# State-space layer with quantised FFN: time steps taken in pairs, with A squared and joined output matrices

**Profiler page.** One profiled execution on the slowest core, in us unless ns is written; L12 is line 12 of the kernel. 1 busy time (PEld: TensorE's weight loads), 2 busy tenths in 40 slices (PEclk: granted clock), 3 DMA queues, 4 the chain that ended last, 5 costly groups with the idle time before them and its releaser, 6 DMA issues.

```text
span 1628.4 us, 33744 instructions
## 1 busy us (share of the span) xinstructions
PE 1582.4 (97%) x10100; PEld 1482.7 (91%) x10100; DVE 1259.0 (77%) x3093; ACT 853.5 (52%) x1734; POOL 816.6 (50%) x1317
## 2 busy tenths in 40 slices
PE   7999999999869999999999999999999999999997
PEld 6888888888768999999999999999999999999996
DVE  2456556444349998988989889898898988989886
ACT  3444444444124555655556555565555655556554
POOL 0000000000036677777777777777777777777763
PEclk9999999999679999999999999999999999999999
DMA  5111111110000101001010010100101001010000
GB/s 136 40 39 42 48 39 52 39 39 13 18 20 17 33 26 32 29 29 32 26 32 29 29 32 26 32 29 29 32 26 32 30 28 32 26 32 29 29 26 24
DMA packets 57532, 54.24 MB, mean 33 GB/s; under 512 B 5286, under 2 KB 57254, under 8 KB 57510
## 3 DMA queue, kind: packets, MB, share of 16 engines
q1 hardware_dynamic: 56822, 53.82, 11.0%
q10 hardware_dynamic: 688, 0.13, 0.1%
HBM read 37.16 MB, written 16.78 MB: 33 GB/s over the span
## 4 chain that ended last, share of the span: by engine, by line
PE 67%; DVE 2%; POOL 1%; ACT 1%; issue 0%; POOLq 0%; DVEq 0%; ACTq 0%
PE bank L950 29%; PE bank L1029 14%; PE bank L992 7%; PE bank L1011 7%; PE bank L941 7%; PE bank L1003 3%; PE bank L1032 2%; DVE h L1160 0%; DVE h L122 0%; DVE h_amax L1167 0%; DVE h L1114 0%; DVE h_q L127 0%; ACT h_q L1072 0%; POOL rstd L929 0%; POOL h_q L908 0%
## 5 line engine op out<-in xcount | busy, mean ns | idle before, releaser
L950 PE MATMUL bank<-guT_hi,xT_hi 128*128 128x352 f32 x1024 | 363.7, 355 | 0.0
L950 PE MATMUL bank<-guT_hi,xT_lo 128*128 128x352 f32 x1024 | 330.1, 322 | 0.0
L950 PE MATMUL bank<-guT_lo,xT_hi 128*128 128x352 f32 x1024 | 329.6, 322 | 0.0
L874 POOL MEMSET eps<- 128x2 f32 x1 | 0.1, 100 | 461.3 <-POOLq L537 461.3
L950 PEld LDWEIGHTS bank<-guT_hi,xT_hi 128*128 128x128 f32 x1024 | 193.3, 189 | 3.2
L950 PEld LDWEIGHTS bank<-guT_lo,xT_hi 128*128 128x128 f32 x1024 | 193.1, 189 | 3.4
L950 PEld LDWEIGHTS bank<-guT_hi,xT_lo 128*128 128x128 f32 x1024 | 192.2, 188 | 0.0
L1160 DVE TENSOR_TENSOR h<-bank,h 128x704 f32<-128x704 f32 x128 | 114.2, 892 | 99.4 <-PE bank L950 95.8
L1029 PE MATMUL bank<-wdT_hi,hT_hi 128*128 128x256 f32 x640 | 182.0, 284 | 2.8 <-ACT hT_lo L1081 2.8
L908 POOL TENSOR_TENSOR h_q<-h_q,h_back 128x704 f32<-128x704 f32 x128 | 178.2, 1392 | 10.0
L1029 PE MATMUL bank<-wdT_hi,hT_lo 128*128 128x256 f32 x640 | 181.8, 284 | 0.0
(11 more groups left out here) (153 smaller groups left out, 4462.9 us busy)
## 6 DMA issues: line engine op xcount, KB each, us to landing
x_tok<-in_L_attn_x_dram SPq DMA_DIRECT2D x32, 512.0 KB, 3.7
rows<-in_L_attn_x_dram SPq DMA_DIRECT2D x128, 128.0 KB, 2.1
out_dram<-rows SPq DMA_DIRECT2D x128, 128.0 KB, 1.7
rows<-in_L_ffn_w_gate_dram SPq DMA_DIRECT2D x1, 704.0 KB
rows<-in_L_ffn_w_up_dram SPq DMA_DIRECT2D x1, 704.0 KB
dn_raw<-in_L_ffn_w_down_dram SPq DMA_DIRECT2D x1, 704.0 KB, 4.3
s_loc<-in_L_attn_W_u_dram SPq DMA_DIRECT2D x1, 256.0 KB, 3.4
s_loc<-in_L_attn_W_g_dram SPq DMA_DIRECT2D x1, 256.0 KB, 3.9
```

What stands on the lines that cost most here:

```text
L950: mm = pe.matmul(bank[:, b + n, 0:HALF_N], a[:, kh, :], w[:, kh, g, n * HALF_N:(n + 1) * HALF_N], start=i == 0, stop=i == len(todo) - 1)
```

**Timings so far.**

- time, median of 3 runs: 1631.85 us (1631.32 to 1635.44)
- the profiled execution, its own time: 1630.22 us
- span of the profile: 1628.4 us
- busy TensorE (PE) / VectorE (DVE) / ScalarE (ACT) / GpSimd (POOL): 1582.4 / 1259.0 / 853.5 / 816.6 us
- mean granted TensorE clock: 0.984
- first instruction of the tile block after the scan and carry blocks (L1096): 462.8 us

**Task.**

```python
def attn(x, W_u, b_u, W_g, b_g, A, Bm, Cm, D):      # x: 32 x 512 x 256, float32
    u = gelu(x @ W_u.T + b_u) * sigmoid(x @ W_g.T + b_g)
    uB = u @ Bm.T
    def step(s, uB_t):
        s = s @ A.T + uB_t
        return s, s @ Cm.T + D
    return scan(step, zeros, uB over time)

def fp4_linear(x, w):      # both rounded to an FP4 grid with one scale per 16 elements
    return fp4(x) @ fp4(w).T

def ffn(x, w_gate, w_up, w_down):                    # 256 -> 704 -> 256
    return fp4_linear(silu(fp4_linear(x, w_gate)) * fp4_linear(x, w_up), w_down)

x = layernorm(x + attn(x))
out = layernorm(x + ffn(x))
```

**Modification.** The recurrence s(t+1) = A s(t) + B u(t+1) is taken two steps at a time. The scan forms w = A B u(2i) + B u(2i+1) with a product matrix AB and keeps w for each pair (w_pair), and, for the even step, adds the direct output C B u(2i) + x + D into r_even. The running state in the scan goes on with A squared. In the tile block a state S (hi and lo parts) enters each pair; one product of S with the joined matrix (CA transposed, C transposed), 512 columns wide, gives the part of two outputs that comes from it, and S then goes to the next pair through A squared in three fp32r passes, plus w. The carried product (AT, d_cur) and the float32 product with CmT are gone. Gate and up products are cut into columns 512 + 512 + 384 instead of four times 352. w_down is quantised in the scan, not in the carry block; GpSimd adds D for the even steps in the scan, with 1024 columns at once. One of the two scale operations for h is dropped.

The core of the diff:

```diff
+            def add_ab(i, squaring=False):
+
+                pe.wait_ge(u_lo_ready, 4 * i + 2)
+                if squaring:
+                    pe.wait_ge(power_kept, i + 1)
+                    pe.wait_ge(power_t_kept, i + 1)
                 for h in range(HALVES):
-                    pe.wait_ge(u_lo_ready, 2 * j + 2)
-
-                    need(pe, s_kept, 2 * j - 1 + h)
-                    need(pe, s_lo_ready, 2 * j - 1 + h)
-                    mm = passes(pe, bank[:, SB + h, :], WB, u_hi, u_lo, h, True, first)
-                    if not first:
-                        pe.wait_ge(s_lo_ready, 2 * j)
-                        mm = passes(pe, bank[:, SB + h, :], WA, s_hi, s_lo, h, False, True)
-                    mm.then_inc(s_ready, 1)
-
-            def square(i):
-
-                M, T = power[i]
-                need(pe, power_kept, i)
-                need(pe, power_t_kept, i)
-                for b, left, right in ((SQ_M, T, M), (SQ_T, M, T)):
-                    if b == SQ_M and i == SQUARINGS - 1:
-                        continue
-                    for mh in range(HALVES):
-                        for kh in range(HALVES):
-                            mm = pe.matmul(bank[:, b, mh * DIM:(mh + 1) * DIM], left[:, kh, mh * P:(mh + 1) * P],
-                                           right[:, kh, :], start=kh == 0, stop=kh == HALVES - 1)
-                mm.then_inc(squared, 1)
-
-            turn(0, 0, 0)
-
+                    need(pe, s_hi_ready, 2 * i - 1 + h)
+                    need(pe, s_lo_ready, 2 * i - 1 + h)
+                    mm = passes(pe, bank[:, SB + h, :], WAB, u_hi, u_lo, h, True, False)
+                mm.then_inc(ab_ready, 1)
+
+            def add_b(i):
+
+                pe.wait_ge(u_lo_ready, 4 * i + 4)
+                for h in range(HALVES):
+                    passes(pe, bank[:, SB + h, :], WB, u_hi, u_lo, h, False, True).then_inc(w_ready, 1)
+
+            def add_a2(i):
+
+                pe.wait_ge(s_lo_ready, 2 * i)
+                for h in range(HALVES):
+                    pe.wait_ge(w_kept, 2 * i + h + 1)
+                    passes(pe, bank[:, SB + h, :], WA2, s_hi, s_lo, h, False, True, on=True).then_inc(s_ready, 1)
+
+            def direct(i):
+
+                pe.wait_ge(u_lo_ready, 4 * i + 2)
+                for n, b in enumerate(CB):
+                    pe.wait_ge(gelu_ready if n == 0 else gate_ready, 4 * i + 3)
+                    for k in range(2):
+                        cols = slice((2 * n + k) * P, (2 * n + k + 1) * P)
+                        todo = [(kh, a, w) for kh in range(HALVES)
+                                for a, w in ((u_hi, split[WCB][0]), (u_hi, split[WCB][1]), (u_lo, split[WCB][0]))]
+                        for t, (kh, a, w) in enumerate(todo):
+                            mm = pe.matmul(bank[:, b, k * DIM:(k + 1) * DIM], a[:, kh, cols], w[:, kh, :],
+                                           start=t == 0, stop=t == len(todo) - 1)
+                    mm.then_inc(cb_ready, 1)
...
+            pe.wait_ge(a_turned_kept, 1)
+            pe.wait_ge(c_turned_kept, 1)
+            product(SB, raw[B_RAW], ACT_f, 2 * DIM).then_inc(product_ready, 1)
+            pe.wait_ge(gelu_ready, 4)
+            pe.wait_ge(gate_ready, 4)
+            product(ZU, raw[A_RAW], ACT_f, DIM).then_inc(product_ready, 1)
+            product(ZG, ACT_f, raw[A_RAW], DIM).then_inc(product_ready, 1)
...
+            def body(i, squaring, quantising):
+                turn(2 * i + 1, i, 1)
+
+                if isinstance(i, int) and i == LAST:
+                    need(pe, r_ready, 2 * i)
+                else:
+                    pe.wait_ge(r_ready, 2 * i)
+                project(2 * i)
+                add_b(i - 1)
+                if not isinstance(i, int) or i > 1:
+                    add_a2(i - 1)
+                else:
+                    pe.wait_ge(w_kept, 2)
+                if not isinstance(i, int) or i < LAST:
+                    turn(2 * i + 2, i + 1, 0)
+                project(2 * i + 1, squaring=i if squaring else None)
+                direct(i)
+                add_ab(i, squaring)
+
+            pairs(pe, body)
+            add_b(LAST)
+            add_a2(LAST)
...
+            def keep_w(i):
+
                 for h in range(HALVES):
-                    if not last:
-                        act.activation(s_hi[:, h, :], bank[:, SB + h, :], ACT.Copy).then_inc(s_hi_ready, 1)
-                    dst = s_loc[:, j, h, :] if isinstance(j, int) else one(s_loc[:, bass.ds(j, 1), h, :], "p j c -> p (j c)")
-                    act.activation(dst, bank[:, SB + h, :], ACT.Copy).then_inc(s_kept, 1)
-
+                    act.wait_ge(w_ready, 2 * i + h + 1)
+                    dst = w_pair[:, i, h, :] if isinstance(i, int) else \
+                        one(w_pair[:, bass.ds(i, 1), h, :], "p i c -> p (i c)")
+                    act.activation(dst, bank[:, SB + h, :], ACT.Copy).then_inc(w_kept, 1)
+
+            def keep_s(i):
+
+                if isinstance(i, int) and i == 0:
+                    act.wait_ge(w_ready, 2)
+                else:
+                    act.wait_ge(s_ready, 2 * i)
+                for h in range(HALVES):
+                    act.activation(s_hi[:, h, :], bank[:, SB + h, :], ACT.Copy).then_inc(s_hi_ready, 1)
...
+            def keep_r(i, n):
+
+                if n == 0:
+                    dve.wait_ge(x_plus_d, i + 1)
+                dve.wait_ge(cb_ready, 2 * i + n + 1)
+                r = r_even[:, i, 2 * n:2 * n + 2, :].rearrange("p k d -> p (k d)") if isinstance(i, int) else \
+                    one(r_even[:, bass.ds(i, 1), 2 * n:2 * n + 2, :], "p i k d -> p (i k d)")
+                dve.tensor_tensor(r, bank[:, CB[n], :], r, ALU.add).then_inc(r_ready, 1)
+
...
-            def inner_product(t, g, b):
+            def inner_product(t, a, b):
 
                 hi, lo = xT_hi[:, t.parity], xT_lo[:, t.parity]
-                for n in range(2):
-                    todo = [(kh, a, w) for kh in range(HALVES)
-                            for a, w in ((hi, guT_hi), (hi, guT_lo), (lo, guT_hi))]
-                    for i, (kh, a, w) in enumerate(todo):
-                        mm = pe.matmul(bank[:, b + n, 0:HALF_N], a[:, kh, :], w[:, kh, g, n * HALF_N:(n + 1) * HALF_N],
-                                       start=i == 0, stop=i == len(todo) - 1)
+                todo = [(kh, x, w) for kh in range(HALVES)
+                        for x, w in ((hi, guT_hi), (hi, guT_lo), (lo, guT_hi))]
+                for i, (kh, x, w) in enumerate(todo):
+                    mm = pe.matmul(flat[:, a:b], x[:, kh, :], w[:, kh, a:b],
+                                   start=i == 0, stop=i == len(todo) - 1)
                 return mm
 
-            def iteration(j, k):
-                carried, new, nxt, mid, old = (Tile(j, k, n) for n in (CARRIED, AHEAD, 1, 0, -BEHIND))
+            def step(m, g, half):
+
+                cols = group_cols(g)
+                todo = [(kh, w, s) for kh in range(HALVES) for w, s in ((A2_hi, S_hi), (A2_hi, S_lo), (A2_lo, S_hi))]
+                for i, (kh, w, s) in enumerate(todo):
+                    mm = pe.matmul(bank[:, NS, half * DIM:(half + 1) * DIM], w[:, kh, half * P:(half + 1) * P],
+                                   s[:, kh, cols], start=i == 0, stop=i == len(todo) - 1)
+                return mm
+
+            def output(t):
+
+                n = DIM if t.fixed and t.m == PAIRS else 2 * DIM
+                todo = [(kh, s, c) for kh in range(HALVES) for s, c in ((S_hi, CC_hi), (S_hi, CC_lo), (S_lo, CC_hi))]
+                for i, (kh, s, c) in enumerate(todo):
+                    mm = pe.matmul(bank[:, Y, 0:n], s[:, kh, t.cols], c[:, kh, 0:n], start=i == 0,
+                                   stop=i == len(todo) - 1)
+                return mm
+
+            def advance(t):
+                sm, g, half = t.step
+
+                need(pe, s_new_ready, 4 * sm + 2 * g + half)
+                step(sm, g, half).then_inc(step_ready, 1)
+
+            def iteration(m, at):
+                new, nxt, mid, old = (Tile(m, at, n) for n in (AHEAD, 1, 0, -BEHIND))
 
                 if old.live:
                     pe.wait_ge(h_q_ready, old.n + 1)
@@ -979,19 +1218,13 @@
                     pe.wait_ge(xT_lo_ready, mid.n + 1)
 
                     need(pe, silu_ready, mid.n)
-                    inner_product(mid, 0, GATE).then_inc(gate_ready, 1)
-
-                if carried.live:
-
-
-                    need(pe, d_kept, carried.n)
-                    if old.live:
-                        need(pe, r2_ready, old.n)
-                    for mh in range(HALVES):
-                        for kh in range(HALVES):
-                            mm = pe.matmul(bank[:, FFN, D_AT + mh * P:D_AT + (mh + 1) * P], AT[:, kh, mh * P:(mh + 1) * P],
-                                           d_cur[:, kh, carried.cols], start=kh == 0, stop=kh == HALVES - 1)
-                    mm.then_inc(d_ready, 1)
```

(177 more changed lines are left out.)

869 lines of the change are left out of this document (478 added, 391 removed).

**Estimate beforehand.** TensorE was taken to bound the tile stage, with VectorE nearly full: about 8.25 us per tile, a 76 us gain. Scan costs (5 and 8 us) and carry and filling savings (12 us) nearly cancel: 1555 us, range 1532 to 1592.

**Effect.** The edit saved 2.5% of the run time.

The changed kernel takes 1591.97 us (median, 1591.48 to 1592.3) against 1631.59 us: a ratio of 0.9753, 95% interval 0.9738 to 0.9767. It is faster by 39.6 us. The forecast was 1555 us with a range up to 1592, so the direction was right, the time lies at the very edge of the range, and the gain was about half of the 77 us forecast.

A forecast was written before the change was run, and what follows sets the result against it.

The forecast's parts named there:

- That TensorE bounds the kernel before, and the direction: Tile stage: TensorE busy 200.00 of 200 us, chain of waits through its matmuls alone; faster by over 0.3% given 0.93.
- The sum for TensorE: Tile stage: products removed, added and recut net 0.77 us less per tile, a floor of 8.08 us, 97 us over 126 tiles.
- The forecast of 8.25 us per tile: Tile stage: VectorE, busy 8.0 us per tile with almost no slack, keeps tiles at about 8.25 us, a gain of 76 us.
- GpSimd gets lighter and won't bind: GpSimd has less work after the change and does not limit the kernel; no size given.
- The rival that VectorE's chain through h sets the pace: Tile stage: VectorE operations each wait for the one before, 9.0 us per tile, kernel about 1655 us; slower given 0.05.
- VectorE's extra half addition as a cost: Tile stage: VectorE gains half an addition of 256 columns per tile, loses one small scale operation; almost no slack at 8.08 us.
- The scan, 13 us more: Scan: squarings and three start products cost some 5 us more, TensorE's wait for ScalarE's copy 8 us.
- The wait of TensorE for ScalarE's copy ahead of the A squared passes: Scan: this wait adds about 0.5 us per pair, 8 us.
- The carry stage and the filling, 12 us less: Carry stage loses the quantising of w_down, tile stage fills with shorter steps: together about 12 us less.

**Why the gain was half of what was forecast.**

**The main cause.** The change takes enough work off TensorE to gain 45.9 us in the tile stage, but there a ring of the other engines stops it at 8.44 us per tile: 8.04 us of VectorE's work and 0.39 us of its waits. VectorE rounds h, GpSimd scales h and then x, ScalarE takes the magnitude of x, VectorE rounds x and works on to the next h. What the change itself adds to the ring is the closing of the state, a copy on ScalarE and a subtraction on GpSimd once in four tiles: with both cut short the kernel took 18.4 us less. The ring is shown from four sides. With a third of the gate and up products left out of the changed kernel the time stayed at 1592.92 us, so TensorE does not limit it. With the same products left out of the kernel before, that kernel stopped at 8.44 us per tile and 1584.10 us, though TensorE's work would have allowed about 1511 (an estimate from the pitch of its matmuls). With GpSimd's scaling of h halved the changed kernel fell to 1574.92 us, and the kernel before with the lighter products fell from 1584.10 to 1553.04 us.

**That TensorE bounds the kernel before, and the direction: right.** Before, VectorE waited for the up product for 17.2 us of 200; the tile time fell from 8.80 to 8.44 us, 45.9 us over 127 tile intervals, when TensorE's work shrank. The clean proof is the kernel before with nothing but TensorE's work reduced, by a third of its gate and up products: 46.8 us less.

**The sum for TensorE, 0.77 us less per tile, a floor of 8.08 us: not reached by the changed kernel.** The tile time of the changed kernel did not come down to where it would show. Its TensorE had gaps (196.25 us busy of 200), and taking 0.95 us of busy time per tile more from it changed nothing. The lowest tile time of any run with all its matmuls was 8.19 us, with GpSimd's scaling of h and VectorE's addition to the state both cut short; TensorE was busy for 895.60 of 900 us in it, which leaves room for a floor near 8.1.

**The forecast of 8.25 us per tile: this is the step that failed.** It was read from VectorE's busy time, 8.0 us per tile, with an allowance of about 0.25 us for waits. VectorE's work came out as said, 8.04 us; the waits came out at 0.39 us. 8.44 instead of 8.25 us is 24 us of the 37 us by which the total was missed. Another 6 us are the starting point: the forecast went down from 8.85 us, the tile time in the middle of the stage, where the mean of all 127 intervals was 8.80. Two things were missed in the waits:

- *The hidden ring.* The wait list of the kernel before shows one wait of VectorE between 600 and 1500 us, and none for ScalarE or GpSimd, because the wait for the up product swallowed them (total, times, longest):

```profile
DVE h L1160 <- PE bank L950: 80.5, 102, 0.9
```

With the lighter products in the kernel before these waits came out at 0.31 us per tile, on top of 8.06 us of work (857.50 us of 900 over 106.4 tiles). A busy time is a lower bound; the ring needs the waits too.

- *The closing of the state, 18.4 us.* It was not in the sum at all. ScalarE's copy and GpSimd's subtraction, 0.63 and 1.48 us once in four tiles, looked light on engines that had time. They made that tile 9.0 us where its neighbours took 8.2 to 8.35. With both cut to 16 of 512 elements the kernel took 1573.61 us, 8.30 us per tile. So of the 0.19 us above the forecast the closing is 0.14, and the rest of the ring 0.05. With the copy alone cut it took 1589.16 us; in its trace the subtraction then fell beside VectorE's work and both took longer.

"GpSimd gets lighter and won't bind" was half right: it does get lighter, 143 to 118 us of 200, and still binds as a leg of the ring.

The ordinary tiles of the changed kernel became shorter than the ring's 8.4 to 8.6 us in the kernel before with lighter products (8.2 to 8.35), and the closing tile took that back. That both kernels stand at 8.44 us per tile is a coincidence of these two terms. Why the ordinary tiles became shorter was not tested.

**The rival that VectorE's chain through h sets the pace, at 9.0 us per tile and 1655 us: right in kind, wrong in price.** A chain through VectorE does pace the changed kernel, but at 8.44 us, below the 8.80 us that TensorE had set, so the change still gained.

**VectorE's extra half addition as a cost: wrong.** It was named among the reasons why VectorE has no slack. Cut to 8 of 256 columns it gave 1591.38 us, within the uncertainty of no change. The trip through GpSimd and ScalarE runs beside it and takes as long. Only with GpSimd's part halved did the same cut give 13.1 us.

**The scan, 13 us more: the total right, the parts not checked.** The scan ended 13.9 us later. The wait of TensorE for ScalarE's copy ahead of the A squared passes, priced at 0.5 us per pair, was at most 0.4 us, and 5.2 us over 13 pairs, where 8 was forecast for all. How the rest divides into start products, squarings and the end of the scan was not measured.

**The carry stage and the filling, 12 us less: half of it.** They gave 3.6 and 2.3 us. Taking the quantising of w_down out of the carry stage freed VectorE, but the fourteen carry steps are a round trip between TensorE and VectorE: VectorE's waits for TensorE between the steps rose from 12.8 to 21.9 us, so that most of the freed time became waiting. In both kernels the granted clock of TensorE is at 0.50 (1.2 GHz) in the middle of this stage. First the kernel before, then the changed one (stretch, its length, busy us and count of TensorE, its weight loads, VectorE, ScalarE, GpSimd, then the clock, DMA share and GB/s):

```profile
440.00:460.00 20.00, 18.70 (x91) 17.80 (x91) 10.44 (x25) 4.19 (x9) 0.00 (x0) 0.50 0.00 0
```
```profile
420.00:440.00 20.00, 16.57 (x90) 13.49 (x88) 4.91 (x9) 4.89 (x8) 0.53 (x2) 1.00 0.03 6
440.00:460.00 20.00, 18.58 (x88) 18.04 (x88) 5.70 (x14) 3.45 (x6) 0.00 (x0) 0.50 0.07 22
```

A carry step takes 2.3 us there in both (442.88 less 440.60 before, 448.32 less 446.05 after), although VectorE has half the work in the second. In the changed kernel it takes 1.44 us near the stage's end (466.92 less 465.48). So the lower clock is no difference between the kernels; most likely it held the step at a length that VectorE's lighter work could not shorten, but no run tested this.

The missed terms add up: 30 us in the tile stage (76 forecast, 45.9 measured; the 24 and 6 us above), 6 us in carry and filling, 1 us in the scan, for 37 us in all.

**What to carry to other kernels.**

When the busiest engine is relieved, the next limit is rarely the next engine's busy time. Follow one tile of the second engine's stream through the others, and add up a full ring with its waits; a wait on the old bottleneck hides all shorter ones. A small operation on a half idle engine is free only if it stands outside that ring, and a cut in one of two parallel branches pays only down to the other. The quickest test of where the floor lies is to make the bottleneck's work lighter in the old kernel before the new one is built: here that one run shows 1584 us. It does not show what the change itself adds to the ring, as the closing of the state did here, so new operations on the ring's engines are priced as well.

**What the runs showed of the hardware.**

Operations of VectorE and GpSimd that both read SBUF took longer when they overlapped. With ScalarE's closing copy shortened, VectorE's rounding of h took 1.32 us instead of 0.89 when it began 0.06 us after GpSimd's 0.63 us multiplication, and GpSimd's subtraction took 1.91 us instead of 1.48 when it began 0.21 us after VectorE's scaling of h (0.97 us). That the overlap is the reason is read from the timeline; no run varied it alone. The Trainium skill, page "SBUF — State Buffer", section "Who interferes with whom", says that a VectorE instruction with two inputs in SBUF contends with a GpSimd instruction that reads SBUF, that the contention is an exclusive lock, and that the order of issue decides who is blocked. The trace agrees on who waits: both VectorE operations have two SBUF inputs, and in each case the second to start was the longer one. The added time was 0.43 us in both, less than the 0.57 and 0.76 us for which the first operation still ran.
